# A chunked recurrence in 64-token chunks, two side by side, in a one-layer language model tower

## The chip, the cores and the metric

The kernel runs on one core of one Trainium2 chip, and it is written directly for the five engines: PE (TensorE, matrix multiplications, with its weight loads shown apart as PEld), DVE (VectorE), ACT (ScalarE), POOL (GpSimd) and SP (SyncE, which only issues transfers here). Each engine executes its own list of instructions strictly in the order written, and engines wait for each other by semaphores. The metric is the device time of one execution in microseconds (us).

## The reference

32 sequences ("batches" below) of 512 tokens go through three layers. The middle one is the one that changes.

```python
h = _L0_tok_ref(x, ...)                       # hashed embedding rows, times a matrix
h = h + _L0_attn_ref(_layernorm(h), ...)      # gated recurrence, 8 heads
h = h + _L0_ffn_ref(_layernorm(h), ...)       # mixture of 8 experts, top 2, between two sigmoid layers
```

The recurrence, for each head (16 key numbers, 32 value numbers), runs over the tokens:

```python
def step(carry, inp):
    C, n, m = carry
    q_t, k_t, v_t, i_t, f_t = inp
    m_new = jnp.maximum(f_t + m, i_t)
    f_act = jnp.exp(f_t + m - m_new)
    i_act = jnp.exp(i_t - m_new)
    C = f_act[..., None, None] * C + i_act[..., None, None] * (k_t[..., :, None] * v_t[..., None, :])
    n = f_act[..., None] * n + i_act[..., None] * k_t
    num = jnp.einsum('bhk,bhkv->bhv', qs, C)
    denom = jnp.maximum(jnp.abs(jnp.einsum('bhk,bhk->bh', qs, n)), jnp.exp(-m_new)) + 1e-06
    h_t = num / denom[..., None]
```

Both kernels compute it in chunks. Inside a chunk, the scores of all pairs of tokens (q times k) are multiplied by a decay matrix W, which is exp of a difference of gate sums and zero for future tokens, and then by the values ("P times V"). What comes from earlier chunks is q times the state C ("inter product"), and each chunk adds an update k times v to the state.

## The kernel before

A batch passes through five groups of parts, named by a letter: h (embedding, projections, gates and their scans), c (recurrence), t (its output projection and the next layer norm), f (first half of the expert layer and the routing), x (the 16 expert chunks and the decoder), l (last layer norm and store). The work is software-pipelined over batches by a table written out by hand: for each engine, `ORDER` lists the parts of one step in the order in which the engine executes them, and `AHEAD` says which batch each letter works on. In step b, h is on batch b+3 (its rows are gathered) or b+2, c on b+1, t and f on b, x on b-1 and l on b-2. Steps -3 to 2 and the last five are written out, those between are a loop of two steps. So parts of five batches lie between each other on every engine, and a part that waits holds up everything that is listed behind it on its engine.

The parts that matter here, with their lines:

- PE: `t_y` (L1089, output projection), `x_exp` (L1141 and L1142, an expert chunk's first product, in two passes), `x_sec` (L1153, its second product, 64 output columns a chunk, two chunks side by side), `c_s` (L1048, scores: keys of 64 rows, 512 columns, two row halves at once), `c_u` (L1054, state update), `c_int` (L1060, inter product), `c_head` (L1072, P times V: for each head 128 columns of weights and 33 columns of data), `t_xnT` (L1097), `c_hoT` (L1082), `x_dec` (L1169), `h_sg` (L1023) and `h_ex` (L1031).
- DVE: `x_exp` (L909, takes an expert chunk out of PSUM; PE's next but one `x_exp` waits for it), `c_p` (L726, scores times decay), `c_u` (L743 to L749), `c_int` and `c_num` (L734, L757, L760), `l_norm` (L939), `l_sum` (L945), `t_y` (L821), `t_st` (L827), `t_xn` (L841), `h_F`, `h_G` and `h_ex` (L692 to L718, gate scans on 8 partitions).
- ACT: `c_exp` (L529, the exponential of W), `h_ex` (L521 to L523) and others.
- POOL: `h_wv` (L425), `l_st` (L449), `c_mask` (L433, puts a large number on future tokens in W), `l_gain` (L453 and L455, gain and offset of the last layer norm, each on 128 by 1024 numbers).
- SP: `c_gw` loads the gate sums, broadcast to 128 partitions, from DRAM into W, one of four chunks at a time.

The chunk is 128 tokens, so that there are four a batch, and the state is handed from one to the next in `cbd`.

## Time and profile before

| | |
|---|---|
| median of 3 runs | 2406.91 us (2402.11 to 2409.84) |
| the profiled execution | 2406.47 us, its span 2404.6 us |
| PE busy | 2250.5 us, 94% |
| DVE busy | 1901.7 us, 79% |
| ACT busy | 974.4 us, 41% |
| POOL busy | 705.8 us, 29% |
| mean granted clock of PE | 0.972 |

The span is what the profile covers; the time has 1.9 us more around it. Matmuls are pipelined, so that PE's busy time is the time in which at least one ran, and the mean of one is longer than the distance between two. A matmul on 32-bit numbers is two instructions in the trace, one weight load and one matmul for each of two passes. Idle time of an engine is put down to the engine that released it last.

### The profile page before, as it was taken

The numbers are of one execution on the slowest core, as the hardware profiler recorded it, in microseconds if no ns is written. First come the engines' busy times: TensorE is split into PE (matmuls) and PEld (weight loads), VectorE is DVE, ScalarE is ACT, GpSimd is POOL, SyncE is SP. The second block draws the span as 40 slices with busy tenths as digits, with TensorE's granted clock in tenths as the row PEclk, the third lists the DMA queues.
The fourth block names the chain that finished last, engine by engine and source line by source line (L and its number), as shares of the span: only waits on it lengthen the run. The fifth ranks groups of instructions, "written<-read, shape, count | busy, mean of one in ns | idle before, by whom it ended". The sixth has DMA issues, their size and how long they took to land.

```text
span 2404.6 us, 38406 instructions
## 1 busy us (share of the span) xinstructions
PE 2250.5 (94%) x10819; PEld 1514.8 (63%) x10819; DVE 1901.7 (79%) x4969; ACT 974.4 (41%) x2401; POOL 705.8 (29%) x748
## 2 busy tenths in 40 slices
PE   3778999999999999999999999999999999999986
PEld 2555666666666666666666666666666666666653
DVE  3467888888888888888888888888888887888853
ACT  0343444434444443444444344444434444443420
POOL 1222332323333232333323233332223333222211
PEclk8578999999999999999999999999999999999998
DMA  3112122112221211222121122222112221211211
GB/s 87 40 40 76 67 76 76 54 58 84 84 83 67 75 57 54 84 84 84 66 84 53 48 84 84 84 69 81 59 43 84 84 84 67 83 58 45 80 50 57
DMA packets 51273, 166.58 MB, mean 69 GB/s; under 512 B 8256, under 2 KB 27464, under 8 KB 46928
## 3 DMA queue, kind: packets, MB, share of 16 engines
q1 hardware_dynamic: 47056, 157.01, 18.5%
q0 software_dynamic: 4096, 8.40, 1.2%
q14 instruction: 99, 0.81, 0.1%
q8 instruction: 22, 0.36, 0.1%
HBM read 147.56 MB, written 17.83 MB: 69 GB/s over the span
## 4 chain that ended last, share of the span: by engine, by line
PE 76%; DVE 14%; issue 6%; SPq 1%; POOL 1%; DMA 1%; ACT 1%; DVEq 0%; POOLq 0%; ACTq 0%
PE Y L1153 11%; PE X L1072 9%; PE Y L1169 6%; PE X L1048 6%; PE Y L1141 6%; PE X L241 5%; PE X L242 5%; PE X L243 5%; PE X L1113 4%; PE Y L1142 4%; PE X L1089 3%; PE X L1060 3%; PE X L1054 3%; DVE hid L909 2%; PE Y L1149 1%
## 5 line engine op out<-in xcount | busy, mean ns | idle before, releaser
L529 ACT ACTIVATE W<-W,acol 128x128 f32<-128x128 f32 x1024 | 313.5, 388 | 599.8 <-POOL W L433 599.8
L909 DVE SCALAR_TENSOR_TENSOR hid<-Y,be1n,gb 128x512 f32<-128x512 f32 x512 | 372.7, 744 | 65.1 <-PE Y L1142 62.3
L1072 PEld LDWEIGHTS X<-vh,W 128*128 128x128 f32 x2048 | 294.8, 195 | 92.1 <-DVE W L726 33.4
L1072 PE MATMUL X<-vh,W 128*128 128x33 f32 x2048 | 283.1, 267 | 14.0 <-DVE W L726 14.0
L1153 PE MATMUL Y<-hid,we 128*64 128x512 f32 x1024 | 277.0, 619 | 1.7 <-DVE hid L909 1.7
L1141 PE MATMUL Y<-conth,we 128*128 128x512 f32 x512 | 245.8, 480 | 27.5 <-DVE hid L909 26.7
L1169 PE MATMUL Y<-decw,hid 128*128 128x256 f32 x1024 | 231.3, 379 | 1.6 <-ACT hid L567 1.6
L433 POOL TENSOR_SCALAR_AFFINE_SELECT W<-W 128x1024 f32<-128x1024 f32 x128 | 140.9, 1100 | 302.4 <-DMA W<-gd 302.3
L1169 PEld LDWEIGHTS Y<-decw,hid 128*128 128x128 f32 x1024 | 189.8, 190 | 25.7 <-ACT hid L567 2.4
L1142 PE MATMUL Y<-contl,we 128*128 128x512 f32 x512 | 203.4, 397 | 0.0
L439 POOL TENSOR_TENSOR rs<-vareps,mhalf 128x4 f32<-128x4 f32 x32 | 32.3, 1008 | 582.0 <-DVE vareps L802 582.0
L726 DVE TENSOR_TENSOR W<-X,W 128x512 f32<-128x512 f32 x256 | 166.9, 683 | 34.1 <-PE X L1048 25.2
L398 POOL DMA_INDIRECT e<-in_emb,idxs x128 | 145.1, 1134 | 58.4 <-issue 31.0
L477 ACT ACTIVATE hh<-X 128x256 f32<-128x256 f32 x128 | 49.4, 386 | 258.8 <-PE X L243 258.8
L1141 PEld LDWEIGHTS Y<-conth,we 128*128 128x128 f32 x512 | 98.1, 192 | 88.7 <-DVE hid L909 52.8
L1048 PE MATMUL X<-qbd,kT 64*128 64x512 f32 x512 | 150.1, 664 | 1.3 <-ACT qbd L504 1.3
L653 DVE COPY kg<-X 128x400 f32<-128x400 f32 x128 | 73.0, 570 | 77.7 <-PE X L243 77.7
L425 POOL TENSOR_TENSOR wv<-vh,exs 128x264 f32<-128x264 f32 x96 | 57.8, 630 | 239.7 <-ACT dcol L523 239.7
L1089 PE MATMUL X<-woutT,hoT 128*128 128x256 f32 x512 | 127.1, 392 | 0.0
L548 ACT ACTIVATE sp<-X,encb 128x512 f32<-128x512 f32 x128 | 85.0, 693 | 86.8 <-PE X L243 86.8
L1113 PE MATMUL X<-sp,s2cwh 128*128 128x512 f32 x256 | 115.3, 593 | 1.6 <-ACT sp L548 1.6
L1153 PEld LDWEIGHTS Y<-hid,we 128*64 128x64 f32 x1024 | 50.7, 135 | 102.0 <-issue 68.7
(214 smaller groups left out, 4605.7 us busy)
## 6 DMA issues: line engine op xcount, KB each, us to landing
W<-gd SPq DMA_DIRECT2D x128, 512.0 KB, 3.5
gb<-gs SPq DMA_DIRECT2D x32, 2048.0 KB, 8.9
out<-z SPq DMA_DIRECT2D x32, 512.0 KB, 3.3
e<-in_emb,idxs POOLq DMA_INDIRECT x128, 2.8
W<-in_we SPq DMA_DIRECT2D x2, 512.0 KB
gb<-in_wall SPq DMA_DIRECT2D x1, 784.0 KB
hid<-in_encw SPq DMA_DIRECT2D x1, 512.0 KB
we<-in_we SPq DMA_DIRECT2D x1, 512.0 KB
```

The costliest lines, as they stand in the source:

```text
L398: pool.indirect_dma_start(out=e[:, u, c, :], out_offset=None, in_=A["emb"], in_offset=bass.IndirectOffsetOnAxis(ap=idxs[:, u, c:c + 1].bit ...
L529: ins = act.activation(W[:, c % 2, h * P:(h + 1) * P], W[:, c % 2, h * P:(h + 1) * P], ACT.Exp, bias=acol[:, c, h:h + 1], scale=-1.0)
L726: dve.tensor_tensor(W[:, c % 2, w], X[j][:], W[:, c % 2, w], ALU.mult).then_inc(p_ok.sem, 1)
L909: dve.scalar_tensor_tensor(out=hid[:, ch % 4, :], in0=Y[ch % 2][:], scalar=be1n[:, ch:ch + 1], in1=gb[:, ch // 2, :], op0=ALU.max, op1=ALU ...
L1048: mm(X[j][:], kT[rows, c * P:(c + 1) * P], qbd[rows, :, c * P:(c + 1) * P], start=True, stop=True).then_inc(s_t.sem, 1)
L1072: ins = mm(X[2][:, h * DV1:(h + 1) * DV1], W[:, c % 2, h * P:(h + 1) * P], vh[:, c, h, :], start=True, stop=True)
L1089: ins = mm(X[3 + j][:, c * D:(c + 1) * D], hoT[:, k, (2 * j + c) * P:(2 * j + c + 1) * P], woutT[:, k, :], start=k == 0, stop=k == 1)
L1113: ins = mm(X[3][:], s2cwh[:, k, :], sp[:, k, :], start=k == 0, stop=k == 3)
L1141: mm(Y[ch % 2][:], w, conth[:], start=True, stop=False)
L1142: mm(Y[ch % 2][:], w, contl[:], start=False, stop=True).then_inc(w1_t.sem, 1)
L1153: mm(Y[2][x:x + M, :], we2[:, ch, :], hid[:, ch % 4, :], start=ch == 1, stop=j == NCH // 2 - 1).then_inc(w2_t.sem, 1)
L1169: ins = mm(Y[j][:, c * D:(c + 1) * D], hid[:, k, t:t + P], decw[:, k, :], start=k == 0, stop=k == 3)
```

## The change

The recurrence now works in chunks of 64 tokens (`L = 64`), of which two lie side by side: an index c still counts four pairs, and r = 0 or 1 is the half. What each engine does for it changes as follows.

- PE scores and updates (`c_us`, instead of `c_s` and `c_u`): for each of the four pairs, four score products of 64 by 64 with 256 columns and four (in the last pair two) updates of 132 columns, each on a quarter of the array.
- PE inter product and P times V (`c_int`, `c_head`): two inter products of 264 columns, one for each half of the output partitions, and onto the same PSUM bank, without being started anew, for each head two products with 64 columns of weights and 33 of data. The values are stored twice, with the other half's rows zero (`vh[:, r]`).
- DVE: `c_p` is one instruction of 512 numbers a pair instead of two; `c_int` and `c_num` are gone from DVE; `c_u` is seven instructions of 132 numbers that write the states `cst`.
- POOL: `c_mask` is an addition of 512 numbers, `c_bd` spreads each state over the heads' blocks (seven times 264 numbers), `c_qd` multiplies the queries by their decay (512 numbers), `h_vh` writes both halves, `h_wv` is two small and one large multiplication.
- ACT: `c_exp` is on 64 instead of 128 columns a head, `c_num` takes the numerators out of PSUM, and `h_dec` makes the decay of the queries, which goes through DRAM (`h_dw`, `c_dr` on SP).
- Gates: on 32 partitions (chunk and head) by 128 tokens. The scan within half chunks needs no carry; the carry over the eight chunks goes through two small products on PE (`h_carry` before `c_hoT`, `h_back` after `x_dec0`), with DVE parts between them.
- SP: W is loaded once a batch in two portions of two pairs.

The table of parts is written anew for all engines. The first step that has all parts is shown here, b = 2, as the program lists it with its waits.

GpSimd, from the end of step 1 into step 2 (L453 and L455 are `l_gain`, L449 is `l_st`, L433 `c_mask`). Before:

```order
L425 TENSOR_TENSOR wv<-vh,exs 128x264 [waits u_t,vh_ok,exs_ok]
L425 TENSOR_TENSOR wv<-vh,exs 128x264 x2
L449 TENSOR_TENSOR rs<-vareps,mhalf 128x4 [waits tn_ok,st4]
L433 AFFINE_SELECT W<-W 128x1024 [waits gw_in]
L453 TENSOR_TENSOR z<-z,lng 128x1024 [waits tn_ok]
L455 TENSOR_TENSOR z<-z,lnb 128x1024 [waits gg_ok]
L433 AFFINE_SELECT W<-W 128x1024 [waits gw_in] x2
L444 TENSOR_TENSOR rs<-vareps,mhalf 128x4 [waits xn_ok,st3]
L433 AFFINE_SELECT W<-W 128x1024 [waits gw_in]
```

And now (L529 and L531 are `l_gain`, L525 `l_st`, L495 `c_mask`, L508 `c_bd`, L502 `c_qd`, L483 to L487 `h_wv`):

```order
L483 TENSOR_TENSOR wv<-exs,rs 128x32 [waits u_t,exs_ok]
L485 TENSOR_TENSOR wq<-wv,rs 128x32 [waits wv_ok]
L487 TENSOR_TENSOR wv<-v,wq 128x32x32 [waits wv_ok]
L495 TENSOR_TENSOR W<-W,future 128x512 [waits gw_in]
L508 TENSOR_TENSOR cbd<-cst,blockmask 128x264 [waits int_t,cst_ok]
L502 TENSOR_TENSOR qd<-qT,decT 128x512 [waits int_t,qT_ok,dr_in]
L525 TENSOR_TENSOR rs<-vareps,mhalf 128x4 [waits tn_ok,st4]
L495 TENSOR_TENSOR W<-W,future 128x512 [waits gw_in]
L508 TENSOR_TENSOR cbd<-cst,blockmask 128x264 [waits int_t,cst_ok] x2
L529 TENSOR_TENSOR z<-z,lng 128x1024 [waits tn_ok]
L531 TENSOR_TENSOR z<-z,lnb 128x1024 [waits gg_ok]
L495 TENSOR_TENSOR W<-W,future 128x512 [waits gw_in]
```

Ahead of `l_gain` now stand one mask more, the query decay and three of the state spreads, each of which waits for its state (`cst_ok`).

VectorE, the first half of step 2. Before (L909 `x_exp`, L726 `c_p`, L945 `l_sum`, L821 `t_y`):

```order
L909 SCALAR_TENSOR_TENSOR hid<-Y,be1n,gb 128x512 [waits dec_t,gb_in,w1_t] x2
L909 SCALAR_TENSOR_TENSOR hid<-Y,be1n,gb 128x512 [waits w2_t,gb_in,w1_t] x2
L726 TENSOR_TENSOR W<-X,W 128x512 [waits dm_ok,s_t] x2
L743 TENSOR_TENSOR cbd<-X,blockmask 128x264 [waits int_t,u_t]
L909 SCALAR_TENSOR_TENSOR hid<-Y,be1n,gb 128x512 [waits w2_t,gb_in,w1_t] x2
L945 TENSOR_TENSOR z<-z,h 128x1024 [waits gg_ok]
L757 COPY num<-X 128x264 [waits num_t]
L821 TENSOR_TENSOR h<-X,hh 128x512 [waits out_ok,y_t]
L726 TENSOR_TENSOR W<-X,W 128x512 [waits dm_ok,s_t] x2
L734 TENSOR_TENSOR tmpI<-X,exs 128x264 [waits num_ok,int_t]
L821 TENSOR_TENSOR h<-X,hh 128x512 [waits out_ok,y_t]
```

And now (L1009 `x_exp`, L860 `c_u`, L848 `c_p`, L1045 `l_sum`, L921 `t_y`):

```order
L1009 SCALAR_TENSOR_TENSOR hid<-Y,be1n,gb 128x512 [waits dec_t,gb_in,w1_t]
L1009 SCALAR_TENSOR_TENSOR hid<-Y,be1n,gb 128x512 [waits w2_t,gb_in,w1_t]
L860 SCALAR_TENSOR_TENSOR cst<-cst,dcol,X 128x132 [waits cst_ok,s_t,u_t] x2
L1009 SCALAR_TENSOR_TENSOR hid<-Y,be1n,gb 128x512 [waits w2_t,gb_in,w1_t] x2
L1045 TENSOR_TENSOR z<-z,h 128x1024 [waits gg_ok]
L921 TENSOR_TENSOR h<-X,hh 128x512 [waits out_ok,y_t]
L848 TENSOR_TENSOR W<-X,W 128x512 [waits dm_ok,u_t,s_t]
L1009 SCALAR_TENSOR_TENSOR hid<-Y,be1n,gb 128x512 [waits w2_t,gb_in,w1_t]
L921 TENSOR_TENSOR h<-X,hh 128x512 [waits out_ok,y_t]
L860 SCALAR_TENSOR_TENSOR cst<-cst,dcol,X 128x132 [waits cst_ok,s_t,u_t] x2
L1009 SCALAR_TENSOR_TENSOR hid<-Y,be1n,gb 128x512 [waits w2_t,gb_in,w1_t] x2
```

`l_sum` stands behind the second and third `c_u` and ahead of the second `c_p`. Before, two `c_p` stood in each of the two places.

TensorE, from the second scores on. Before (L1048 scores, L1060 inter product, L1072 heads, L1141 and L1142 `x_exp`, L1153 `x_sec`, L1054 update):

```order
L1141 MATMUL Y<-conth,we 128x512 [waits hid_ok]
L1142 MATMUL Y<-contl,we 128x512
L1072 MATMUL X<-vh,W 128x33
L1048 MATMUL X<-qbd,kT 128x512 [waits p_ok,cbd_ok]
L1048 MATMUL X<-qbd,kT 128x512
L1060 MATMUL X<-cbd,qT 128x264 [waits num_ok,cbd_ok]
L1153 MATMUL Y<-hid,we 64x512 [waits hid_ok]
L1153 MATMUL Y<-hid,we 64x512
L1054 MATMUL X<-wv,kg 128x264 [waits p_ok,wv_ok]
L1072 MATMUL X<-vh,W 128x33 [waits tmpi_ok,vh_ok,p_ok]
```

And now (L1160 and L1166 `c_us`, L1183 heads, L1252 and L1253 `x_exp`, L1264 `x_sec`, L1173 inter product; the third group of heads follows the row after the next `x_exp`):

```order
L1160 MATMUL X<-wv,kg 64x132 [waits cst_ok,p_ok]
L1160 MATMUL X<-wv,kg 64x132 x3
L1166 MATMUL X<-qbd,kT 64x256 x4
L1183 MATMUL X<-vh,W 64x33 x8
L1252 MATMUL Y<-conth,we 128x512 [waits hid_ok]
L1253 MATMUL Y<-contl,we 128x512
L1252 MATMUL Y<-conth,we 128x512 [waits hid_ok]
L1253 MATMUL Y<-contl,we 128x512
L1264 MATMUL Y<-hid,we 64x512 [waits hid_ok]
L1264 MATMUL Y<-hid,we 64x512
L1173 MATMUL X<-cbd,qd 64x264 [waits num_ok,qd_ok,cbd_ok]
L1173 MATMUL X<-cbd,qd 64x264
```

The updates of a pair stand directly before its scores, and both ahead of the second half of the heads of the pair before.

The core of the diff (the rest are shapes, constants that are prepared once, and semaphores):

```diff
         kT = sb("kT", [P, S])
-        vh = sb("vh", [P, NT, NH, DV1])
-        wv = sb("wv", [P, NT - 1, NH, DV1])
+        vh = sb("vh", [P, 2, NT, NH, DV1])
+        wv = sb("wv", [P, NT, NH, DV1])
+        wq = sb("wq", [P, NT, NH])
+        rsr = sb("rsr", [P, 2, NT])
...
+                "x_sec1 x_exp5 c_us1 c_head4 c_head5 c_head6 c_head7 x_exp6 x_exp7 "
+                "x_sec2 c_int1 x_exp8 c_head8 c_head9 c_head10 c_head11 x_sec3 x_exp9 c_us2 c_head12 c_head13 "
...
             "pool": order(
-                "l_st c_mask0 l_gain c_mask1 c_mask2 t_st c_mask3 c_norm h_st h_vh g_rows h_wv"),
+                "c_mask0 c_bd1 c_qd l_st c_mask1 c_bd2 c_bd3 l_gain c_mask2 c_bd4 c_bd5 t_st c_mask3 c_bd6 c_bd7 c_norm h_st h_vh g_rows h_wv"),
...
+            def c_dr(b, u, half):
+
+                sp_.wait_ge(dw_in.sem, dw_in.at(b, 64))
+                sp_.sem_inc(passed, 1)
+                sp_.wait_ge(qd_ok.sem, qd_ok.at(b, 0))
+                sp_.sem_inc(passed, 1)
+                sp_.dma_start(decT[:], gdec.rearrange("h d p t -> (h d) (p t)")).then_inc(dr_in.sem, 16)
+
+            def c_gw(b, u, half, k):
+
+                if k == 0:
                     sp_.wait_ge(gd_in.sem, gd_in.at(b, 16))
                     sp_.sem_inc(passed, 1)
                 else:
-                    sp_.wait_ge(gw_in.sem, gw_in.at(b, 16 * c))
+                    sp_.wait_ge(gw_in.sem, gw_in.at(b, 32))
                     sp_.sem_inc(passed, 1)
-                sp_.wait_ge(num_t.sem, num_t.at(b, max(c - 1, 0)))
-                sp_.sem_inc(passed, 1)
-                sp_.dma_start(W[:, c % 2, :], gd[c].rearrange("h t -> (h t)").unsqueeze(0).broadcast_to((P, NH * P))).then_inc(gw_in.sem, 16)
+                if not (isinstance(b, int) and b < 1):
+                    sp_.wait_ge(num_t.sem, num_t.at(b - 1, 4 * k + 4))
+                    sp_.sem_inc(passed, 1)
+                for r in range(2):
+                    src = gd[r, 2 * NH * k:2 * NH * (k + 1), :].rearrange("q t -> (q t)").unsqueeze(0).broadcast_to((L, 2 * NH * L))
+                    sp_.dma_start(W[r * L:(r + 1) * L, 2 * k:2 * k + 2, :].rearrange("p c n -> p (c n)"), src).then_inc(gw_in.sem, 16)
 
...
+                pool.tensor_tensor(wv[:, :, :, DV], exs[:, 1], bc(rs[:, u, :], (P, NT, NH)), ALU.mult).then_inc(wv_ok.sem, 1)
+                pool.wait_ge(wv_ok.sem, wv_ok.at(b, 1))
+                pool.tensor_tensor(wq[:], wv[:, :, :, DV], bc(rs[:, u, :], (P, NT, NH)), ALU.mult).then_inc(wv_ok.sem, 1)
+                pool.wait_ge(wv_ok.sem, wv_ok.at(b, 2))
+                pool.tensor_tensor(flat[:, :, 0:DV], v[:].rearrange("p c (h d) -> p (c h) d", d=DV),
+                                   bc(wq[:].rearrange("p c h -> p (c h)"), (P, NG, DV)), ALU.mult).then_inc(wv_ok.sem, 1)
...
-                pool.affine_select(out=r, in_=r, compare_op=ALU.is_ge, fill=far, base=0,
-                                   pattern=[[0, NH], [1, P]], channel_multiplier=-1).then_inc(masked.sem, 1)
+                r = W[:, c, :].rearrange("p (h t) -> p h t", t=L)
+                pool.tensor_tensor(r, r, bc1(future[:], (P, NH, L)), ALU.add).then_inc(masked.sem, 1)
+
+            def c_qd(b, u, half):
+
+                pool.wait_ge(dr_in.sem, dr_in.at(b, 16))
+                pool.wait_ge(qT_ok.sem, qT_ok.at(b, 1))
+                pool.wait_ge(int_t.sem, int_t.at(b, 0))
+                pool.tensor_tensor(qd[:], qT[:], decT[:], ALU.mult).then_inc(qd_ok.sem, 1)
+
+            def c_bd(b, u, half, s):
+
+                pool.wait_ge(cst_ok.sem, cst_ok.at(b, s))
+                pool.wait_ge(int_t.sem, int_t.at(b, 2 * ((s - 4) // 2) + 2 if s > 4 else 0))
+                pool.tensor_tensor(cbd[:, slot(s)].rearrange("p (g n) -> p g n", n=HW), bc1(cst[:, s - 1], (P, 2, HW)),
+                                   blockmask[:].rearrange("p h d -> p (h d)").rearrange("p (g n) -> p g n", n=HW),
+                                   ALU.mult).then_inc(cbd_ok.sem, 1)
 
...
+            def h_G(b, u, half):
+
+                dve.wait_ge(back_t.sem, back_t.at(b, 1))
+                every = X[2][0:NG, 160:160 + 2 * NT].rearrange("q (c r) -> q r c", r=2)
+                dve.tensor_tensor(mi4[:], every, bc1(chunkmask[:], (NG, 2, NT)), ALU.mult).then_inc(scan.sem, 1)
...
+            def c_p(b, u, half, c):
+                dve.wait_ge(s_t.sem, s_t.at(b, 4 * c + 4))
+                dve.wait_ge(u_t.sem, u_t.at(b, min(4 * c + 4, 14)))
+                dve.wait_ge(dm_ok.sem, dm_ok.at(b, c + 1))
+                w = W[:, c, :].rearrange("p (j n) -> p j n", j=2)
+                dve.tensor_tensor(w, X01[:, :, 0:4 * L], w, ALU.mult).then_inc(p_ok.sem, 1)
+
+            def c_u(b, u, half, c):
...
+            def h_carry(b, u, half):
+
+                pe.wait_ge(scan.sem, scan.at(b, 5))
+                pe.wait_ge(qT_ok.sem, qT_ok.at(b, 1))
+                pe.sem_inc(passed, 1)
+                mm(X[2][0:NH, 128:128 + 4 * NT], chunksum[:], cr[:].rearrange("q k c r -> q (k c r)"),
+                   start=True, stop=True).then_inc(carry_t.sem, 1)
+
+            def h_back(b, u, half):
+
+                pe.wait_ge(scan.sem, scan.at(b, 8))
+                pe.sem_inc(passed, 1)
+                mm(X[2][0:NG, 160:160 + 2 * NT], chunksel[:], mst[:, 0:2 * NT], start=True, stop=True).then_inc(back_t.sem, 1)
 
...
+            def c_us(b, u, half, c):
 
                 if c == 0:
+                    pe.wait_ge(wv_ok.sem, wv_ok.at(b, 3))
                     pe.wait_ge(qbd_ok.sem, qbd_ok.at(b, 4))
...
-                   start=True, stop=True).then_inc(u_t.sem, 1)
+                    pe.wait_ge(cst_ok.sem, cst_ok.at(b, 2 * c))
+                    pe.wait_ge(p_ok.sem, p_ok.at(b, c))
+                pe.sem_inc(passed, 1)
+                for r in range(2 if c < NT - 1 else 1):
+                    rows = slice(r * L, (r + 1) * L)
+                    for g in range(2):
+                        half_k = slice(CK - CO + g * M, CK - CO + (g + 1) * M)
+                        mm(X[r][g * M:(g + 1) * M, 4 * L:4 * L + HW], kg[rows, c, half_k],
+                           wv[rows, c, 4 * g:4 * g + 4].rearrange("p h d -> p (h d)"), start=True, stop=True).then_inc(u_t.sem, 1)
+                for r in range(2):
+                    t = slice(c * P + r * L, c * P + (r + 1) * L)
+                    for j in range(2):
...
             def c_int(b, u, half, c):
-                pe.wait_ge(cbd_ok.sem, cbd_ok.at(b, c))
+                pe.wait_ge(cbd_ok.sem, cbd_ok.at(b, 2 * c + 1))
+                pe.wait_ge(qd_ok.sem, qd_ok.at(b, 1))
                 pe.wait_ge(num_ok.sem, num_ok.at(b, c))
-                mm(X[2][:, 0:NH * DV1], qT[:, c * P:(c + 1) * P], cbd[:].rearrange("p h d -> p (h d)"),
-                   start=True, stop=True).then_inc(int_t.sem, 1)
+                for r in range(2):
+                    mm(X[2][r * L:(r + 1) * L, 0:NH * DV1], qd[:, c * P + r * L:c * P + (r + 1) * L], cbd[:, slot(2 * c + r)],
+                       start=True, stop=False).then_inc(int_t.sem, 1)
 
...
-                    ins.then_inc(num_t.sem, 1)
+                for r in range(2):
+                    ins = mm(X[2][r * L:(r + 1) * L, h * DV1:(h + 1) * DV1], W[:, c, h * L:(h + 1) * L], vh[:, r, c, h, :],
+                             start=False, stop=h == NH - 1)
+                    if h == NH - 1:
+                        ins.then_inc(num_t.sem, 1)
```

## Rows read from the trace of the kernel before

**Rows 1.** The page's first part: busy time, share, instructions.
```profile
PE 2250.5 (94%) x10819; PEld 1514.8 (63%) x10819; DVE 1901.7 (79%) x4969; ACT 974.4 (41%) x2401; POOL 705.8 (29%) x748
```

**Rows 2.** Windows: stretch, busy per engine, granted clock; then one line's instances.
```profile
600.00:1882.60 1282.60, 1254.84 (x6158) 850.28 (x6157) 1080.10 (x2843) 558.66 (x1377) 405.16 (x426) 1.00 0.21 73
...
L1031 PE MATMUL X<-ident,ex x128: 250/252/437, 75.6 to 2234.8; 104*128 104x104 f32 x128
```

**Rows 3.** Groups by form, PE and PEld: busy us, mean ns, idle before.
```profile
L1072 PE MATMUL X<-vh,W 128*128 128x33 f32 x2048 | 283.1, 267 | 14.0 <-DVE W L726 14.0
L1048 PE MATMUL X<-qbd,kT 64*128 64x512 f32 x512 | 150.1, 664 | 1.3 <-ACT qbd L504 1.3
L1054 PE MATMUL X<-wv,kg 128*128 128x264 f32 x192 | 69.9, 447 | 4.5 <-DVE W L726 4.5
...
L1153 PEld LDWEIGHTS Y<-hid,we 128*64 128x64 f32 x1024 | 50.7, 135 | 102.0 <-issue 68.7 <-DVE hid L909 30.8
...
L963 PEld LDWEIGHTS X<-halves,gb 128*64 128x64 f32 x16 | 0.9, 222 | 0.2 <-issue 0.2
```

**Rows 4.** Timeline of PE: start us, us, what; the program's start, then steady state.
```profile
26.51 1.02 PE L963 MATMUL X<-halves,gb 128*64 128x1 f32 x16
...
1205.07 0.48 PE L1141 MATMUL Y<-conth,we 128*128 128x512 f32 x1
...
1205.61 0.97 PE L1072 MATMUL X<-vh,W 128*128 128x33 f32 x8
1206.52 1.08 PE L1153 MATMUL Y<-hid,we 128*64 128x512 f32 x4
1207.53 0.41 PE L1072 MATMUL X<-vh,W 128*128 128x33 f32 x2
```

**Rows 5.** Groups by form, POOL.
```profile
L453 POOL TENSOR_TENSOR z<-z,lng 128x1024 f32<-128x1024 f32 x32 | 76.2, 2381 | 37.0 <-DVE z L939 37.0
L455 POOL TENSOR_TENSOR z<-z,lnb 128x1024 f32<-128x1024 f32 x32 | 75.5, 2359 | 2.5
...
L425 POOL TENSOR_TENSOR wv<-vh,exs 128x264 f32<-128x264 f32 x96 | 57.8, 630 | 239.7 <-ACT dcol L523 239.7
```

**Rows 6.** Groups by form, DVE.
```profile
L909 DVE SCALAR_TENSOR_TENSOR hid<-Y,be1n,gb 128x512 f32<-128x512 f32 x512 | 372.7, 744 | 65.1 <-PE Y L1142 62.3
L726 DVE TENSOR_TENSOR W<-X,W 128x512 f32<-128x512 f32 x256 | 166.9, 683 | 34.1 <-PE X L1048 25.2 <-ACT W L529 7.6
...
L945 DVE TENSOR_TENSOR z<-z,h 128x1024 f32<-128x1024 f32 x32 | 38.9, 1215 | 4.9 <-POOL z L455 4.9
```

**Rows 7.** Timeline of DVE in one step.
```profile
1207.40 1.40 DVE L827 BATCH_NORM_STATS2 bst<-h 128x6 f32<-128x256 f32 x4
...
1209.57 0.75 DVE L909 SCALAR_TENSOR_TENSOR hid<-Y,be1n,gb 128x512 f32<-128x512 f32 x1
...
1213.04 2.16 DVE L841 TENSOR_SCALAR hm<-h,mv,rs 128x256 f32<-128x256 f32 x4
```

**Rows 8.** Timelines around the start of the next step: PE, then ACT, POOL, DVE.
```profile
1255.72 1.99 PE L1089 MATMUL X<-woutT,hoT 128*128 128x256 f32 x8
...
1256.94 0.17 ACT L523 ACTIVATE dcol<-X 128x4 f32<-128x4 f32 x1
...
1259.11 1.04 POOL L449 TENSOR_TENSOR rs<-vareps,mhalf 128x4 f32<-128x4 f32 x1
1260.13 1.08 POOL L433 TENSOR_SCALAR_AFFINE_SELECT W<-W 128x1024 f32<-128x1024 f32 x1
...
1260.26 2.07 DVE L939 TENSOR_SCALAR z<-z,mvf,rs 128x256 f32<-128x256 f32 x4
```

**Rows 9.** Timelines where the scan begins: DVE, then PE.
```profile
1245.12 0.68 DVE L900 COPY gT<-X 8x512 f32<-8x512 f32 x1
...
1246.31 1.03 PE L1082 MATMUL X<-ident,hm 128*128 128x128 f32 x8
```

**Rows 10.** Timeline of PE around 2030 us; in brackets idle before, and releaser.
```profile
2030.54 0.50 PE L1141 MATMUL Y<-conth,we 128*128 128x512 f32 x1 [1.02 <-DVE hid L909]
...
2033.27 0.80 PE L1141 MATMUL Y<-conth,we 128*128 128x512 f32 x1
```

335 lines of the change are left out of this document (182 added, 153 removed), and 20 rows, old and new, of the table ORDER.

## The prediction

> **What bounds the kernel now.** I read the page's busy shares first, then windows over the steady stretch, the groups by form for each engine, and the timelines of one step. PE is busy for 94% of the span and DVE for 79% [rows 1]. Between 600 and 1882.6 us PE is busy for 1254.84 of 1282.6 us at a granted clock of 1.00 [rows 2]. `h_ex` runs once a batch, first at 75.6 and last at 2234.8 us [rows 2]: 2159.2 / 31 = 69.65 us a batch, of which PE idles 27.8 / (1282.6 / 69.65) = 1.5 us. So a batch costs what PE needs, and what PE waits for is small: DVE's `x_exp` above all. POOL, busy 29%, waits most of the time.
>
> **What PE saves.** Per batch, by path cost and not by mean duration:
>
> - P times V: eight records (four heads, two passes each) start at 1205.61 and the next group at 1206.52 [rows 4], 0.114 us each; 64 a batch are 7.3 us. After: 128 records with 64 columns of weights, in pairs on the two halves of the output. Two halves do run together in this kernel: in `x_sec` four records take 1.01 us (1206.52 to 1207.53) [rows 4]. The same form as the new one is L963: 16 records in 1.02 us [rows 4], 0.128 a pair, in which a load took 222 ns where the same load takes 135 in steady state [rows 3]. Bounds for a pair are 0.128 (as it stands) and 0.057 (half of 0.114, since half the columns are loaded). I take 0.065, near the lower end, because L963 ran when loads were slow: 64 x 0.065 = 4.2, saved 3.1 us. At the upper end it is 8.2, and 0.9 are lost.
> - Scores: 150.1 us / 32 = 4.7 a batch [rows 3], two row halves of 512 columns at once. After: four quarters of 256 columns at once, half of it and a little for entering and leaving another tiling: 2.6. Saved 2.1; between 0 (quarters do not overlap more than halves) and 2.4.
> - Updates: 69.9 / 32 = 2.2 for three of 264 columns [rows 3]; after, 14 of 132 columns, four at once, 1.1. Saved 1.1. The inter product's two halves of 264 columns together are one before; there are four instead of three: even with what is saved in transposes for the gates.
> - More changes between tilings: -0.5.
>
> Sum: 5.8 us a batch off PE. If PE stayed the bound in 30 steps that hold all parts, the profiled execution (2406.47, span 2404.6, half a microsecond below the median 2406.91) would become 2406.5 - 174 = 2232.
>
> **What PE then waits for.** The new table moves waits in front of things that PE needs. I walked one step from PE's `t_y0` (time 0, 1255.72 in rows 8), taking every instruction's end as the later of its engine's last end and what it waits for. Durations: `x_exp` 0.54 on PE (1205.07 to 1205.61), `x_sec` 1.0 [rows 4]; on DVE `x_exp` 0.74, 0.68 for 512 numbers from PSUM (`c_p`, `t_y`), `l_sum` 1.2 [rows 6], `l_norm` 2.1 [rows 8], `t_st` 2.2 (1207.40 to 1209.57), `t_xn` 2.2 [rows 7]; on POOL 0.63 for 264 numbers, 2.4 for 1024, so 1.2 for 512 [rows 5]; 1.0 for a power [rows 8]. Not shown is `c_u` with 132 numbers from PSUM: between 0.15 and 0.68, I take 0.35, since it has a quarter of `c_p`'s columns and a fixed part.
>
> 1. `c_us0`: ACT has `exs` at 1.4 (1257.11) [rows 8]. POOL's `h_wv` follows: two small ones 0.5, one of 1024 numbers 2.4; all three are now needed: 4.3. PE is there after `t_y0` (1.7) and two `x_exp` (1.1) at 2.8. **Stall 1.6.**
> 2. `x_exp4` needs DVE's `x_exp2`, behind `l_norm`, which needs POOL's `l_st`. Before, `l_st` ran at 1259.11, ahead of the mask [rows 8]. Now POOL has `c_mask0` (to 5.5), `c_bd1` (waits for `c_u0`, 5.5, to 6.2), `c_qd` (7.4), `l_st` (8.4); DVE `l_norm` 10.5, `x_exp2` 11.3. PE (`c_us0` to 5.1, `t_y1` 6.7, `x_exp2`, the bias product 1.0, `x_sec0`, `x_exp3`) is there at 10.0. **Stall 1.3.**
> 3. The second pair's heads need `c_p1`. PE ends `c_us1` at 15.3. From there: `c_u2` 0.35, POOL `c_bd3` 0.63, `l_gain` 2.38 + 2.36, DVE `l_sum` 1.2, `t_y0` 0.65, `c_p1` 0.65: 8.2 us. PE has beside it heads 0.5, `x_exp6` and 7 1.1, `x_sec2` 1.0, `c_int1` 0.5, `x_exp8` 0.55: 3.65. **Stall 4.6**, the largest; nothing else that PE has is listed before these heads.
> 4. After `c_us2` (26.7): `c_u4`, `x_exp8` and 9, `c_p2`, `t_st`, `x_exp10` are 0.35 + 1.4 + 0.65 + 2.2 + 0.75 = 5.35 on DVE before PE may begin `x_exp12`; PE has 3.1. **Stall 2.2** (in two pieces).
> 5. After `c_us3` (35.5): `c_u6` 0.35, `c_p3` 0.65, `x_exp12` 0.74, `t_xn` 2.2 are 3.9 on DVE before `t_xnT`; PE has four heads, 0.5. **Stall 3.3.**
> 6. `h_carry` stands before `c_hoT` and needs five DVE operations after the gT copy, which ends at 1245.80, 0.5 us before PE comes to `c_hoT` at 1246.31 [rows 9]. On 256 and 128 numbers I take 0.25, 0.5, 0.3, 0.5, 0.2 and 0.25 for the gaps: 2.0. **Stall 1.5.** `h_back` stands behind `x_dec0`, 3.4 us later, and finds its scan ready; DVE waits for it, but its `c_hoT` and `x_dec` still end before PE needs them.
>
> Sum 14.5. Of the 1.5 us that PE idles now, about 0.9 lie at the same `x_exp` and are not counted twice. A batch is 69.65 - 5.8 + 14.5 - 0.9 = 77.5 us, +7.8. DVE loses four of eight `c_p` (2.7 us a batch), `c_int`, `c_num` and most of its scans; POOL gains seven `c_bd` (4.4), `c_qd` (1.2) and a larger `h_vh` and `h_wv` [rows 5, 6]. None of the two fills up: the chain is made of engines that wait for each other in turn, so DVE's saving gives nothing back.
>
> 30 steps x 7.8 = 234; a few more preparations, 5; and the clock. After an idle of 1.02 us at 2029.5 PE's next `x_exp` but a few took 0.80 instead of 0.50 us, in a spell at the lower clock [rows 10]; each `x_exp` loses 0.3 to 0.5 us in it, and three passed, 1.3 us. With five stalls longer than that in a step I add 1 us a batch, 30. The sum: 2406.5 + 234 + 5 + 30 = 2675.
>
> **The rivals.**
>
> A. PE stays the bound, because POOL's chain is shorter than I walk: 2232, and 2395 at worst. For it: PE's work really falls by 5.8, and DVE and ACT have room. Against it: stall 3 alone has 4.74 us of `l_gain`, measured to 1% in every batch. It decides once the stalls sum to less than 5.8 + 0.9.
>
> B. The walk is right in kind and double in size, since a late PE lets the others catch up: half of the stalls, 7.3: 69.65 - 5.8 + 7.3 - 0.9 = 70.25, with the extras 2406.5 + 18 + 20 = 2445, and up to 2590. I walked forward from each stall, so little of this should remain.
>
> C. The clock stays at half for long spells, because each step now has five idle stretches of 1.3 to 4.6 us: each costs 1.3 us or more, 6.5 a batch instead of 1: 2675 + 165 = 2840. For it: 1.02 us of idle were followed by such a spell once; against it: stalls of 0.4 to 0.9 us come every step now and the clock is 1.00 [rows 2]. The Trainium skill (TensorE: Matmul & The Clock Gate, "Why this matters for your kernels") has the same direction: an idle stretch between bursts throws the engine back to the lower of its two clocks, 1.2 instead of 2.4 GHz.
>
> D. The pairs of P times V do not run at 0.065 but at 0.128 us. The sixteen heads outside stalls then take 32 x 0.063 = 2.0 us more a batch: 2675 + 60 = 2735. The Trainium skill speaks for such a floor: "TensorE: Matmul & The Clock Gate", section "Wait — 56ns, not 53.3ns?", says that with hardware decode off each matmul costs about 62 ns of the sequencer, which binds once the array's work is shorter; that is 0.124 a pair, and the sum by it 2730. L963 at 0.064 a record does not exclude it; no row of this trace shows 64-column loads at full clock with so few columns of data.
>
> That the change does not do what it says is no rival: the parts stand in the lists of the program as described.
>
> **Chances.** My forecast (2590 to 2760) 0.50; C 0.13; D within it or above, 0.07; B 0.12; A 0.18. Within 0.3%, which is about what a measurement here can tell from no change, lies only the seam of A and B: 0.03. Faster 0.18, slower 0.79. The range for 8 in 10 runs from B's lower end to C: 2440 to 2860. The forecast's own is 2590 to 2760.
>
> **What would show it.** In the profile after: PE busy near 78% and its group of heads with the longest idle before it, put down to DVE's `c_p`; POOL's `l_gain` released by its own `c_bd`, and DVE's `l_sum` idle before it by 4 us, put down to POOL; `t_xnT` idle by 3 us, put down to `t_xn`; the small product of `h_carry` idle by 1.5, put down to the scan; POOL's `wv` followed by an idle before `c_us0`. `h_ex` once in 77.5 us. For the saving: heads' busy time near 5 us a batch, scores near 2.6. The forecast is wrong if PE is busy above 90%, or if `l_sum` starts without waiting. If PE's records of `x_exp` have a mean well above 0.48 and 0.40 us, C holds.

## The result, and the profile after

The changed kernel takes 3101.42 us (median of 4 runs, 3091.92 to 3108.49) against 2406.95 for the one before: a ratio of 1.2885, 95% interval 1.2845 to 1.2926. The prediction was 2675 us with a range up to 2860. The sign was right, the size was not: 695 us were lost where 268 were forecast, and the time lies outside the range. The profiled execution has a span of 3099.0 us.

The page of the changed kernel first: busy times, the granted clock in 40 slices, and the chain that ended last (shares of the span by engine). Below them the stretch from 600 to 1900 us (busy time by engine, granted clock, DMA share, GB/s), and the instances of `h_ex`.

```profile
PE 2383.3 (77%) x14243; PEld 1458.2 (47%) x14243; DVE 1682.5 (54%) x4723; ACT 947.0 (31%) x2561; POOL 1029.0 (33%) x1166
...
PEclk8679989989989889888888989899898898889898
...
PE 30%; issue 29%; DVE 16%; POOL 10%; DMA 5%; SPq 3%; ACT 1%; DVEq 1%; POOLq 0%; ACTq 0%
...
600.00:1900.00 1300.00, 1021.12 (x6136) 624.17 (x6136) 720.40 (x2027) 409.87 (x1111) 447.34 (x501) 0.89 0.16 49
...
L1142 PE MATMUL X<-ident,ex x32: 247/248/423, 70.5 to 2901.0; 96*128 96x96 f32 x32
```

PE is busy 77% of the span, as forecast (78%), where it was 94% [rows 1]; but a share of busy time says nothing of the clock. In the steady stretch the mean granted clock is 0.89 where it was 1.00 [rows 2]. `h_ex` stands (2901.0 - 70.5) / 31 = 91.3 us apart on average, 93.9 in the steady middle, instead of 69.65. What PE waits for (us in total, times, longest):

```profile
PE Y L1252 <- DVE hid L1009: 202.0, 92, 5.9
PE X L1183 <- DVE W L848: 167.4, 30, 5.8
PE X L1208 <- DVE hm L941: 83.5, 32, 4.7
PE X L1160 <- POOL wv L487: 47.8, 31, 5.9
PE X L1241 <- DVE g L994: 35.8, 30, 3.6
...
PE Y L269 <- ACT hid L652: 22.0, 29, 0.8
PE Y L269 <- DVE oTl L1014: 19.8, 31, 1.4
```

The first five rows are the waits at `x_exp`, the heads, `t_xnT`, `c_us0` and the transposes of the gates; the last two are at `x_c2s`. One step on PE, around its two largest waits (start, us, what, idle before it), and the same stretch in windows, with PE's clock behind POOL's column:

```profile
1318.88 0.40 PE L1253 MATMUL Y<-contl,we 128*128 128x512 f32 x1
1324.19 0.80 PE L1252 MATMUL Y<-conth,we 128*128 128x512 f32 x1 [4.92 <-DVE hid L1009]
...
1340.76 1.07 PE L1183 MATMUL X<-vh,W 128*64 128x33 f32 x16 [5.77 <-DVE W L848]
1341.63 1.96 PE L1264 MATMUL Y<-hid,we 128*64 128x512 f32 x4
...
1348.85 1.08 PE L1264 MATMUL Y<-hid,we 128*64 128x512 f32 x4
```

```profile
1320.00:1324.00 4.00, 0.00 (x0) 0.00 (x0) 2.85 (x5) 1.92 (x9) 2.35 (x3) 0.85 0.09 19
1324.00:1328.00 4.00, 3.81 (x26) 2.13 (x26) 2.40 (x5) 0.40 (x2) 0.75 (x1) 0.50 0.00 0
1328.00:1332.00 4.00, 4.00 (x40) 1.78 (x36) 0.94 (x2) 0.39 (x1) 0.51 (x1) 0.79 0.00 0
```

PE idles from 1319.3 to 1324.2, and what follows runs at 0.50 (1.2 GHz) until about 1330. The same four records of `x_sec` take 1.96 us behind the second idle stretch and 1.08 seven microseconds later. Over sixteen steady batches, taking each PE record from its start to the next one's start and leaving idle time apart, a batch of 93.85 us is 20.3 us idle, 17.75 us of work at the lower level and 55.8 us at full clock. If every kind of record had the mean spacing that it has at full clock, the work would be 66.3 us. Before, the same count gives 1.5 idle and 68.5 of work, all at full clock. So the 23.8 us by which a batch is longer fall into three parts (between them they hold all of it, by the way they are counted):

| us a batch | predicted | measured |
|---|---|---|
| PE's work at full clock | -5.8 | -2.2 |
| idle of PE | +13.6 | +18.8 |
| lower clock | +1.0 | +7.2 |
| sum | +8.8 | +23.8 |

Now the idle at `x_exp4`, read backwards. DVE has `l_norm` (L1039) late, because POOL has `l_st` (L525) late; on POOL that stands behind `c_mask0` (L495), `c_bd1` (L508) and `c_qd` (L502). Timelines of POOL, of SP's queue, and of DVE:

```profile
1311.06 1.92 POOL L487 TENSOR_TENSOR wv<-v,wq 128x1024 f32<-128x1024 f32 x1
1316.91 1.27 POOL L495 TENSOR_TENSOR W<-W,future 128x512 f32<-128x512 f32 x1 [3.93 <-DMA W<-gd]
1318.13 0.75 POOL L508 TENSOR_TENSOR cbd<-cst,blockmask 128x264 f32<-128x264 f32 x1
1318.84 1.27 POOL L502 TENSOR_TENSOR qd<-qT,decT 128x512 f32<-128x512 f32 x1
1320.07 1.05 POOL L525 TENSOR_TENSOR rs<-vareps,mhalf 128x4 f32<-128x4 f32 x1
...
1336.97 1.26 POOL L495 TENSOR_TENSOR W<-W,future 128x512 f32<-128x512 f32 x1
```

```profile
1308.35 3.12 SPq L371 DMA_DIRECT2D gdec<-dec  x4
1312.28 1.14 SPq L394 DMA_DIRECT2D W<-gd  x2
1314.59 0.34 SPq L379 DMA_DIRECT2D decT<-gdec  x1
```

```profile
1321.15 2.33 DVE L1039 TENSOR_SCALAR z<-z,mvf,rs 128x256 f32<-128x256 f32 x4 [6.00 <-POOL rs L525]
...
1337.05 2.27 DVE L1045 TENSOR_TENSOR z<-z,h 128x1024 f32<-128x1024 f32 x1 [4.17 <-POOL z L531]
```

POOL is free at 1313.0 and waits 3.93 us for W's load, which SP issues only at 1312.28, behind the decay row's four transfers, and these wait for ACT to finish the row (3.1 us a batch) and take 3.1 us to issue. My walk had `c_mask0` start at once. And `l_sum` (L1045) takes 2.27 us, not 1.2.

### The profile page after: what moved, and what is told of

The parts are those of the page before. It is cut to its first block, busy times and chain, and to the rows that moved or that the text cites. A ratio compares the mean times of both kernels' runs of the same rounds, so it can differ in the third digit from the quotient of the medians.

```text
span 3099.0 us, 46582 instructions
## 1 busy us (share of the span) xinstructions
PE 2383.3 (77%) x14243; PEld 1458.2 (47%) x14243; DVE 1682.5 (54%) x4723; ACT 947.0 (31%) x2561; POOL 1029.0 (33%) x1166
## 4 chain that ended last, share of the span: by engine, by line
PE 30%; issue 29%; DVE 16%; POOL 10%; DMA 5%; SPq 3%; ACT 1%; DVEq 1%; POOLq 0%; ACTq 0%
PE Y L1264 5%; PE Y L1280 4%; SPq L371 3%; DMA W<-gd 3%; PE Y L1252 2%; POOL z L529 2%; POOL z L531 2%; DVE z L1045 2%; PE X L1183 2%; PE X L269 2%; PE X L270 2%; PE X L271 2%; PE X L1224 2%; POOL W L495 2%; DVE hid L1009 2%
## 5 line engine op out<-in xcount | busy, mean ns | idle before, releaser
L609 ACT ACTIVATE W<-W,acol 128x64 f32<-128x64 f32 x1024 | 258.5, 335 | 677.2 <-POOL W L495 677.2
L1252 PE MATMUL Y<-conth,we 128*128 128x512 f32 x512 | 289.9, 566 | 205.2 <-DVE hid L1009 202.0
L1009 DVE SCALAR_TENSOR_TENSOR hid<-Y,be1n,gb 128x512 f32<-128x512 f32 x512 | 372.8, 745 | 56.8 <-PE Y L1253 51.9
L508 POOL TENSOR_TENSOR cbd<-cst,blockmask 128x264 f32<-128x264 f32 x224 | 167.4, 748 | 570.9 <-DVE cst L860 558.1
L1264 PE MATMUL Y<-hid,we 128*64 128x512 f32 x1024 | 343.1, 755 | 2.5 <-DVE hid L1009 2.4
L1183 PE MATMUL X<-vh,W 128*64 128x33 f32 x4096 | 194.8, 248 | 167.4 <-DVE W L848 167.4
L1252 PEld LDWEIGHTS Y<-conth,we 128*128 128x128 f32 x512 | 108.9, 213 | 453.3 <-DVE hid L1009 270.7
L1183 PEld LDWEIGHTS X<-vh,W 128*64 128x64 f32 x4096 | 175.4, 166 | 262.8 <-DVE W L848 182.2
L860 DVE SCALAR_TENSOR_TENSOR cst<-cst,dcol,X 128x132 f32<-128x132 f32 x192 | 66.7, 347 | 383.4 <-PE X L1166 383.4
L1253 PE MATMUL Y<-contl,we 128*128 128x512 f32 x512 | 225.8, 441 | 0.0
L495 POOL TENSOR_TENSOR W<-W,future 128x512 f32<-128x512 f32 x128 | 162.2, 1267 | 127.8 <-DMA W<-gd 127.8
L1039 DVE TENSOR_SCALAR z<-z,mvf,rs 128x256 f32<-128x256 f32 x128 | 71.6, 620 | 181.8 <-POOL rs L525 181.8
L474 POOL TENSOR_SCALAR vh<-v,rs,rsr 128x256 f32<-128x256 f32 x256 | 142.2, 569 | 8.0 <-POOL rsr L469 8.0
L1200 PE MATMUL X<-woutT,hoT 128*128 128x256 f32 x512 | 132.6, 404 | 13.9 <-issue 13.1
L1045 DVE TENSOR_TENSOR z<-z,h 128x1024 f32<-128x1024 f32 x32 | 69.4, 2169 | 126.5 <-POOL z L531 126.5
```

Of the source, the lines that this page charges most:

```text
L474: pool.tensor_scalar(vh[:, r, c, :, 0:DV], v[:, c, :].rearrange("p (h d) -> p h d", d=DV), rs[:, u, c:c + 1], rsr[:, r, c:c + 1], ALU.mult ...
L495: pool.tensor_tensor(r, r, bc1(future[:], (P, NH, L)), ALU.add).then_inc(masked.sem, 1)
L508: pool.tensor_tensor(cbd[:, slot(s)].rearrange("p (g n) -> p g n", n=HW), bc1(cst[:, s - 1], (P, 2, HW)), blockmask[:].rearrange("p h d -> ...
L609: ins = act.activation(W[:, c, h * L:(h + 1) * L], W[:, c, h * L:(h + 1) * L], ACT.Exp, bias=acol[:, c, h:h + 1], scale=-1.0)
L1009: dve.scalar_tensor_tensor(out=hid[:, ch % 4, :], in0=Y[ch % 2][:], scalar=be1n[:, ch:ch + 1], in1=gb[:, ch // 2, :], op0=ALU.max, op1=ALU ...
L1045: dve.tensor_tensor(z[:], z[:], h2[:, u], ALU.add).then_inc(out_ok.sem, 1)
```

## The experiments

The ratios are to the kernel before, measured beside each run (2405 to 2407 us). All but e5 are edits of the changed kernel; their savings are against its 3101.42.

**e1, e2, e3: the two waits on POOL.** The first moves `l_st` to the front, the second `l_gain` ahead of the two `c_bd`, the third both.

```diff
-"c_mask0 c_bd1 c_qd l_st c_mask1 c_bd2 c_bd3 l_gain c_mask2 ..."
+"l_st c_mask0 c_bd1 c_qd c_mask1 c_bd2 c_bd3 l_gain c_mask2 ..."   e1
+"c_mask0 c_bd1 c_qd l_st c_mask1 l_gain c_bd2 c_bd3 c_mask2 ..."   e2
+"l_st c_mask0 c_bd1 c_qd c_mask1 l_gain c_bd2 c_bd3 c_mask2 ..."   e3
```

> The changed kernel with one move on POOL: l_st stands ahead of c_mask0 instead of behind c_mask0, c_bd1 and c_qd. After, PE idles 4.9 us a batch at x_exp4, behind l_norm, behind l_st, behind c_mask0, which itself waits 3.9 us for the DMA of W. Theory 1 (POOL's queue holds l_st back, and the clock is at its lower level for some 6.8 us behind each such idle stretch): the idle stretch falls to about 1 us, its spell at the lower clock goes (about 3 us), so 7 us a batch: 2890 us, between 2860 and 2930. Theory 2 (what really comes late is W and the decay row from DRAM: c_p0 and c_int0 need them at once): the wait moves a few instructions on, to c_int0 or the first heads, and stays above 3 us: 3040 us or more. Theory 3 (the clock does not follow the idle stretches): the idle goes, the clock does not: about 2980 us.

> The changed kernel with one move on POOL: l_gain (4.7 us) ahead of c_bd2 and c_bd3 instead of behind them. l_norm is ready 1 us after c_mask1, and POOL idles 4.2 us there. Theory 1 (step 3 of the prediction: l_sum and with it c_p1 and the second pair's heads wait for l_gain): the 5.8 us before the heads go whole and their spell at the lower clock too; c_bd2 is about 1.6 us later, which costs PE nothing: 8 to 9 us a batch, 2840 us, between 2800 and 2890. Theory 2 (the two engines' chain is long anyway, and c_bd2 1.6 us later moves the wait to c_us1 or c_int1): less than half of it, 2980 us or more. Theory 3 (clock not bound to the stretch): about 2930 us.

> Both moves of the two runs beside it. If the stretches are independent, what each saves adds up: about 2640 us by theory 1, and the mean granted clock is 0.97 or more. If only one of them can be taken away because the chain of engines is as long as the step, the sum of the two savings is missed by more than a third, 2800 us or more.

Measured: e1 2905.2 us (ratio to before 1.2077, 1.2045 to 1.2109), e2 2897.1 (1.2042, 1.2012 to 1.2072), e3 2721.9 (1.1311, 1.1284 to 1.1338). The waits of PE in e1, in e2, and the steady stretch of e3:

```profile
PE X L1183 <- DVE W L848: 172.0, 53, 5.8
...
PE Y L1252 <- DVE hid L1009: 66.9, 66, 2.3
```

```profile
PE X L1183 <- DVE W L848: 30.1, 30, 1.0
```

```profile
600.00:1900.00 1300.00, 1104.17 (x7100) 685.23 (x7098) 811.76 (x2340) 471.61 (x1281) 528.74 (x578) 0.96 0.18 57
```

In e1 the wait at `x_exp` falls from 202.0 to 66.9 us and the time by 196; in e2 the wait at the heads from 167.4 to 30.1 and the time by 204. Each move gives back 135 to 137 us of waiting and 60 to 70 more. Those are the clock: work at the lower level falls from 17.75 us a batch to 10.6 in e1, 10.8 in e2 and 6.5 in e3. The two savings add up to 400, measured 380. So they are nearly independent. Theory 1 holds for the mechanism in all three, less well for the size: e2 ends 7 us above its range, and e3, forecast at 2640 us and a mean clock of 0.97 or more, took 82 us more at 0.942, mostly because each move alone had brought less than forecast. What is missing between 400 and 380 us is a wait that neither move has alone, the inter product for the later `c_bd`:

```profile
PE X L1173 <- POOL cbd L508: 35.4, 29, 1.8
```

In e1 no new wait appeared at `c_int0` beyond some 0.5 us a batch (28.0 us in all, 10.5 in the changed kernel), so W and the decay row were late for `l_st`, not for the recurrence itself.

**e4: `l_sum` and POOL.** `c_mask2` stands behind `c_bd4` instead of ahead of it.

> The changed kernel with c_mask2 behind c_bd4 on POOL, so that nothing of POOL's runs while DVE's l_sum does. l_sum takes 2.27 us after and 1.2 before, and it begins 0.08 us after POOL's next operation of 1.26 us has begun. Theory 1 (DVE's operation with two inputs in SBUF waits until POOL's running operation has ended): l_sum takes 1.2 us again, the idle before the second pair's heads falls from 5.8 to 4.7: 3070 us. Theory 2 (l_sum is slow for another reason, such as its operands' place): l_sum stays at 2.27, the time at 3100 us.

Measured: 3057.9 us (1.2695, 1.2662 to 1.2729). The group of `l_sum` in the changed kernel, then in e4 (busy us, mean ns, idle before):

```profile
L1045 DVE TENSOR_TENSOR z<-z,h 128x1024 f32<-128x1024 f32 x32 | 69.4, 2169 | 126.5 <-POOL z L531 126.5
```

```profile
L1045 DVE TENSOR_TENSOR z<-z,h 128x1024 f32<-128x1024 f32 x32 | 39.2, 1224 | 126.4 <-POOL z L531 126.4
```

The same operation behind the same wait takes 1224 instead of 2169 ns once POOL's next one is gone: in the step above `l_sum` ends 1.09 us after POOL's add has ended, about its own time. `l_norm` at 1321.15 shows it too, though it reads one tile only: 2.33 us with POOL's next mask add begun straight after the 1320.07 row, 1.62 us in e1, where POOL does nothing beside it; the first of its four instructions takes 1.36 instead of 0.40. The Trainium skill (SBUF — State Buffer, "SBUF: two separate sides") has this rule: DVE and GpSimd share one pair of ports under an exclusive lock, taken for example by a DVE operation with two inputs in SBUF against a GpSimd operation that reads SBUF, and the later one blocks for the whole instruction. By that rule, the trace agrees: in the step above the two overlap by 1.18 us, and `l_sum` takes 1.05 longer than alone. The time fell by 43 us, 13 more than 32 times 0.95; that rest was not taken apart.

**e7: the order of the loads on SP.** The load of W's first half stands ahead of the decay's four transfers.

```diff
-"c_gw0 c_dr c_gw1 f_gs l_store f_gates h_gd h_dw"
+"c_dr c_gw1 f_gs l_store f_gates h_gd h_gw0 h_dw"    h_gw0: c_gw0 of the next batch, one step sooner
```

> The changed kernel with the load of W's first half (c_gw0) ahead of the four transfers of the decay row (h_dw) on SP, instead of behind them. After, c_mask0 on POOL waits 3.9 us for this load, and l_st, l_norm and x_exp4 stand behind it. Theory 1 (the prediction missed that the decay's transfers, 3.1 us of issuing, delay W's load): W is there some 4 us earlier, x_exp4's idle falls from 4.9 to 1 or 2 us: 2900 to 2950 us. Theory 2 (c_qd, which stands ahead of l_st as well, waits for the decay row's own way through DRAM, which lands near 1318 in the step where W lands at 1316.9): less than 1 us a batch is gained: 3070 to 3100 us.

Measured: 3090.6 us (1.2842, 1.2821 to 1.2864): theory 2. POOL in e7:

```profile
1021.07 1.27 POOL L495 TENSOR_TENSOR W<-W,future 128x512 f32<-128x512 f32 x1 [0.36 <-DMA W<-gd]
...
1025.92 1.28 POOL L502 TENSOR_TENSOR qd<-qT,decT 128x512 f32<-128x512 f32 x1 [2.78 <-DMA decT<-gdec]
```

The wait for W is gone (0.36 us), and `c_qd` waits 2.78 us for the decay row instead. SP issues W's load 3.8 us after the write of the gate sums (L361) instead of 7.6. Two paths through DRAM stand in front of `l_st`; making one faster gives 11 us, taking `l_st` out of their way gives 196.

**e5, e6, e9: is it idleness that lowers the clock?** e5 is the kernel before with twelve `bn_stats` more on DVE ahead of `t_xn`. e6 and e9 are the changed kernel with products for PE to do in its two largest waits:

```diff
+for _ in range((11, 14)[k]):      # e6: (20, 24)
+    mm(X[2][:, 288:512], ident[:], woutT[:, 0, 0:224], start=k == 0, stop=k == 0)
-"... x_exp3 x_exp4 ... c_int1 x_exp8 c_head8 ..."
+"... x_exp3 c_fill0 x_exp4 ... c_int1 x_exp8 c_fill1 c_head8 ..."
```

> The kernel before (all its tilings of 128) with twelve further bn_stats of 256 numbers on DVE ahead of t_xn, into a tile that nothing reads: by 0.35 us each about 4.2 us in which DVE does nothing that PE waits for, in front of t_xn and t_xnT. The question is only what the clock does. Theory 1 (an idle stretch of PE by itself throws the clock to its lower level, whatever the tilings): PE idles about 4 us at one place in every step, the records of x_exp behind it are at 0.8 instead of 0.5 us, the mean clock falls to 0.94 to 0.96, and a batch costs the stretch and about 3 us more: some 7 us, 2620 us. Theory 2 (the lower clock of the changed kernel comes from its tilings of 64 columns and rows): the clock stays at 0.97, a batch costs the stretch alone: 2530 us.

> The changed kernel with products that nothing reads, in a part of the bank X2 that is free: 20 of 128 by 224 ahead of x_exp4 and 24 ahead of the second pair's heads, some 4 and 5 us of work, put where PE idles 4.9 and 5.8 us for other engines. The waits stay, only PE is not idle in them. Theory 1 (it is the idleness that lowers the clock): the two spells at the lower level go, clock 0.94 or more, and x_exp and x_sec behind them take full speed: 5 to 6 us a batch less with more work done, 2930 us. Theory 2 (the clock is lowered for another reason, or the end of the waits moves with PE's work): no gain, 3100 us or more, since the added products cost time wherever the wait was shorter than they are.

> The run with products that nothing reads again, with 11 and 14 of them instead of 20 and 24: each turned out to be two records of 0.19 us, so the 44 were 16.7 us of work for 10.7 us of waits, and the clock stayed up (0.954) while the time rose to 3168 us. Now 4.2 us stand in the stretch of 4.9 us ahead of x_exp4 and 5.3 us in that of 5.8 us ahead of the heads. Theory 1 (idleness alone lowers the clock): the same mean clock of about 0.95, and the time falls by the two spells, 5 us a batch: 2950 us, between 2920 and 3000. Theory 2 (the spells cost little, since what runs in them has slack behind it): 3060 us or more at the higher clock.

Measured: e5 2562.8 us (1.0652, 1.0631 to 1.0673), mean clock 0.939; e6 3168.4 (1.317, 1.3148 to 1.3192), 0.954; e9 2985.3 (1.2408, 1.2369 to 1.2446), 0.949. PE in e5, and windows of that stretch (PE busy, clock, DMA):

```profile
1204.56 1.13 PE L1051 MATMUL X<-qbd,kT 64*128 64x512 f32 x4
...
1213.00 2.08 PE L1051 MATMUL X<-qbd,kT 64*128 64x512 f32 x4 [2.85 <-DVE tmpU L747]
```

```profile
1209.00:1213.00 4.00, 1.15 (x9) 0.78 0.00 0
1213.00:1217.00 4.00, 4.00 (x11) 0.50 0.00 0
```

In e5 the 4.0 us on DVE became 2.85 us of idle on PE, at the scores and not at `t_xnT`, and behind it the clock is at 0.50 with the tilings of 128: four records of the scores take 2.08 us there, 1.13 a few microseconds before. The batch is 5.1 us longer, 2.4 by idle and 2.7 by the clock. The time is nearer to the forecast of theory 2, but only because the stretch is shorter than I had put it; what the theories differ in, the clock, is theory 1's. e6 was mis-sized by me (44 products are 88 records, 16.7 us a batch) and its time says little, yet the clock rose while more work was done. e9, with 9.5 us of added work a batch, is 116 us faster than the changed kernel: idle 11.4 us a batch, lower level 6.8 instead of 17.75. The work that nobody needs pays for itself. Idleness alone brings the lower level where all tilings are of 128 (e5), and filling it takes the lower level away (e9): so the idleness is the cause.

**e8, e10, e11, e12: how far the order decides.** The operations of the changed kernel in other orders on all engines; none is added or left out (e11 and e12 take `l_gain` apart into its two). The orders were found by walking the waits as the prediction did, with the durations of the trace after, one part moved at a time. From e8 to e10 only `f_gT` moves:

```diff
-pe  "... h_gates x_c2s1 x_c2s2 x_c2s3 h_k f_gT x_dec0 h_carry c_hoT ..."      e8
+pe  "... h_gates x_c2s1 x_c2s2 f_gT x_c2s3 h_k x_dec0 h_carry c_hoT ..."      e10
-dve "... f_top f_gate h_q c_norm h_F f_gT h_m ..."
+dve "... f_top f_gate f_gT h_q c_norm h_F h_m ..."
```

The order of POOL, and what moved most on PE, in e11:

```diff
-pool "c_mask0 c_bd1 c_qd l_st c_mask1 c_bd2 c_bd3 l_gain c_mask2 c_bd4 c_bd5 t_st c_mask3 c_bd6 c_bd7 ..."
+pool "l_st c_mask0 c_mask1 l_gain0 c_qd c_bd1 l_gain1 c_mask2 c_bd2 c_bd3 c_bd4 c_bd5 c_mask3 t_st c_bd6 c_bd7 ..."
-pe   "... x_exp4 c_int0 c_head0 ... c_us1 ... x_sec2 c_int1 x_exp8 c_head8 ..."
+pe   "... x_exp4 c_us1 x_sec1 x_exp5 x_exp6 c_int0 c_head0 ... x_exp8 c_us2 x_sec3 x_exp9 c_int1 c_head8 ..."
```

> The changed kernel with the same operations on the same engines, in another order on all of them, found by walking the program's waits with the durations of the trace after: l_st first and l_gain behind c_mask1 on POOL, c_p1 ahead of l_sum on DVE, the products of the recurrence spread between x_exp, c_norm, t_xn and the scan placed so that PE is late for each. Nothing is added or left out. Theory 1 (PE really has less to do, 66.3 us a batch at the full clock against 68.1 to 68.5 before, and only the order hid it): stalls of 1 to 2.5 us are left, the clock is 1.00 in the steady stretch, a batch takes 67.5 to 69 us: 2290 to 2370 us, faster than before. Theory 2 (the stalls move on to other places, since POOL's and DVE's chain is as long as the step): above 2450 us. Theory 3 (waits too short to show as idle make up the saving, as in x_exp, where 0.675 us pass instead of 0.578): about 2400 us, no different from before.

> The reordered run again, with one thing moved: the transposes of the gates and their copy (f_gT) stand three places earlier on PE and three on DVE. The reordered run missed its forecast (2484 us for 2290 to 2370) by two waits that its profile puts to issue: PE stands 4.6 to 5.1 us at t_y, once in two batches, where the loop jumps back, and 2 to 3 us at c_int0. Theory 1 (the program's code is fetched by the same 16 DMA engines, behind the 2 MB load of the gates, which in the reordered run is still under way from 1212 to 1218 when the loop jumps at 1216, and the decay row queues behind it as well): with the gates 2 to 3 us sooner each of the two waits loses about that: 2.5 us a batch, 2400 us, between 2370 and 2430; PE itself waits 1.5 us more for the gates. Theory 2 (a jump costs 5 us whenever PE is not waiting anyway): no gain, 2480 us or a little more for the wait at the gates.

> The changed kernel's operations in a further order, found by the same walk over the waits once it held two more things, the jump's fetch behind the gates' load and the decay row behind it too; l_gain is split into its two operations, which stand apart on POOL. c_int0 stands behind three x_exp more, so that the decay row is there. Theory 1 (the walk now holds what decides): 68 to 69 us a batch with the clock at 1.00: 2300 to 2360 us. Theory 2 (other fetches, contention and the clock take back what the order gives): 2400 us or more.

> A second such order, with x_exp0 ahead of t_y0 and the heads of two chunks drawn together later in the step. By the same walk 68.5 us a batch, of which 1.6 us in two batches are the jump: 2300 to 2360 us if the walk holds, 2400 us or more if not. The two orders differ most in how much work stands between the gates' copy and the jump, so if only one is fast, that is where to look.

Measured: e8 2483.6 us (1.0319, 1.0305 to 1.0333), e10 2457.2 (1.0213, 1.0192 to 1.0233), e11 2356.0 (0.9784, 0.976 to 0.9808), e12 2405.4 (0.9994, 0.9976 to 1.0013). By its number e8 is theory 2's. A batch of it is 73.4 us: 64.9 of work counted at full clock, 5.5 idle and 3.0 by the lower clock. Its two largest waits are put to issue, that is, to nothing the profile can name. Below are these waits of PE, the start of the gates' load on SP, windows of PE around a loop jump (busy, clock, DMA share, GB/s), the waits of e10, and what the pages of the kernel before and of the changed one count on the queue that fetches instructions (packets, MB, share):

```profile
PE X L1173 <- issue: 60.9, 20, 6.6
PE X L1200 <- issue: 58.1, 12, 5.1
```

```profile
1211.56 0.34 SPq L409 DMA_DIRECT2D gb<-gs  x1
```

```profile
1212.00:1216.00 4.00, 4.00 (x21) 1.00 0.88 328
1216.00:1221.00 5.00, 0.02 (x1) 0.98 0.66 218
```

```profile
PE X L1241 <- DVE g L994: 51.5, 32, 3.7
PE X L1173 <- issue: 40.2, 22, 6.1
...
PE X L1200 <- issue: 26.9, 12, 2.6
```

```profile
q8 instruction: 22, 0.36, 0.1%
```

```profile
q8 instruction: 137, 2.24, 0.3%
```

Twelve times, once in two batches where the loop jumps back, PE stands 4.6 to 5.1 us at `t_y0` (L1200). The 2 MB load of the gates is under way when that wait begins: the DMA engines are 0.88 busy in the 4 us before and 0.66 in the wait. In the changed kernel the jump came after most of that load, and the waits at the same place are 13.1 us in all, most of them 0.7 to 1.2. In e10, with the gates' load 2 to 3 us sooner, this wait halved, 58.1 to 26.9.

What ends it stands in the DMA packets of the traces. Queue 8 fetches PE's instructions: its packets rise from 137 to 166 in e6, which adds products on PE alone, and stay at 22 in e5, which adds instructions on DVE alone. At each of the 60 jumps with this wait (the changed kernel, e8, e10, e11 and e12, twelve each) a block of 16 KiB on this queue has landed 1.5 to 1.9 us before PE goes on. In e8 it lands 3.0 to 3.5 us after the wait has begun, in e10 0.3 to 1.0 after, in the changed kernel before it (but for one). So PE waits at the jump for its own instructions. The kernel before has no such wait: between 400 and 2200 us it fetched 4 blocks on this queue, the changed kernel 85. The Trainium skill (Runtime: NRT & Kernel Launch, "Instruction fetch mechanics") has the rule: each engine fetches its instructions in 16 KiB blocks through a DMA queue of its own, in sequence, and a taken branch to a page that it does not hold at that moment forces a fetch before it can go on. By that rule, the trace agrees at every jump. That the gates' load holds the block back is what e8 against e10 suggests; no run changed that alone.

The other wait, at `c_int0` (L1173), is POOL's, though it is put to issue. In all 20 cases of e8 and all 22 of e10 PE goes on 0.10 us after `c_qd` (L502) has ended. One of them in e8, POOL and then PE:

```profile
1302.16 1.26 POOL L502 TENSOR_TENSOR qd<-qT,decT 128x512 f32<-128x512 f32 x1
```

```profile
1303.53 1.15 PE L1173 MATMUL X<-cbd,qd 128*64 128x264 f32 x4 [2.84 <-issue]
```

POOL was late there by 3.3 us of waiting for W's load. In e10 this wait lost a third, 60.9 to 40.2, but PE itself now waits 51.5 us for the gates, so 26 us are left of the gain where I had expected 80. The direction is theory 1's.

e11 is 2.2% faster than the kernel before (1.9 to 2.4), inside its forecast. The first lines of its page and its waits of PE:

```profile
PE 2141.1 (91%) x14243; PEld 1388.3 (59%) x14243; DVE 1637.3 (70%) x4723; ACT 951.0 (40%) x2561; POOL 1040.4 (44%) x1166
...
PEclk8788999999999999999999999999999999999998
```

```profile
PE X L1162 <- issue: 30.5, 17, 2.4
PE X L1202 <- issue: 30.0, 12, 3.0
```

It has 3.3 us of idle, 2.85 at the lower level and 62.8 at full clock, a batch of 68.9 us; counted at full clock its work is 64.4 us, 4.1 below the kernel before. So the new form of the recurrence does save PE work. Whether the kernel before would gain as well from an order found in this way was not tried. Of the two waits the second is the jump; the first (L1162, `c_us1`) ends in all 17 cases 0.10 us after DVE's `c_p0`.

e12 missed its forecast of 2300 to 2360 us and ends level with the kernel before, at 4.4 us of idle and 3.8 at the lower level. The jump, where I had said to look, is not what sets it apart: it costs 32.2 us in e12 and 30.0 in e11. e12 waits 35.6 us where e11 waits 6.1, for DVE ahead of `h_gates` (L1109); the rest was not taken apart.

## Why the prediction was right or wrong

- **The sign, and that waits in front of PE decide**: right. Each wait that I named is there, at its instruction, but for one. Two steps failed: the clock, which I priced at 1 us a batch and which took 7.2, and the waits, 13.6 forecast and 18.8 measured, of which the one at `x_exp4` went furthest wrong.
- **What PE saves**, 5.8 forecast, 2.2 measured. The pair of P times V was right: at full clock a record takes 36 ns, a pair 0.072 us (0.065 taken). Wrong was what I subtracted it from: 64 times 0.114 is a stretch without other work; over the steady batches the heads took 6.6 us before, not 7.3, and take 4.65 after: 1.9, not 3.1. Scores save 1.9 (2.1 forecast), updates 0.7 (1.1). I had costed the inter product's four instead of three at nothing; they cost 0.5. And I did not see `x_exp`: its two records follow each other in 0.675 us instead of 0.578 at full clock, 1.5 us a batch. In the new list `x_exp` often stand side by side; that DVE's `hid` sets that pace is my reading, and since 0.61 to 0.62 are left in e8 and e11 it is not the whole of it; no run isolates it.
- **Stall 1**, `c_us0` behind `h_wv`: 1.6 forecast, 47.8 / 31 = 1.5, in the steady batches 1.3. Right.
- **Stall 2**, `x_exp4`: 1.3 forecast, 4.9 measured. Of the waits this one failed most. I let `c_mask0` begin when POOL was free. Its input comes through DRAM, and SP issues it behind four transfers of the decay row that the change adds and that take 3.1 us to issue. I counted POOL's instructions one by one and SP's not at all, though the order of SP's list stood beside them. e1 shows the price, 196 us; e7 shows that the decay row itself would have cost nearly the same.
- **Stall 3**, the second pair's heads: 4.6 forecast, 5.8 measured; the chain `c_bd3`, `l_gain`, `l_sum`, `c_p1` was right, and e2 shows it. Of the 1.2 us too few 1.05 are `l_sum`, which I took from a trace in which POOL was idle beside it; e4 gives them back (4.7). The old trace had a sign of it: `l_norm` took 2.07 us there beside POOL's mask [rows 8], and takes 1.62 alone in e1.
- **Stalls 4 and 5**, `x_exp10` and 12, and `t_xnT`: 2.2 and 3.3 forecast, 1.7 (0.47 and 1.25 in the step at 1307.8) and 2.6 measured. The first is right within half a microsecond, the second 0.7 too high.
- **Stall 6**, `h_carry`: 1.5 forecast, 0.2 measured. The five small scans are there, but PE comes late. In its place stand waits that I had not listed: `x_c2s` 1.4, the gates' transposes 1.1, `f_route` 0.4, `t_y0` at the jump 0.45. The first three follow DVE's and ACT's work in the second half of the step, which I had taken to be covered as before; the last is the fetch of PE's instructions, of which the change makes more.
- **The clock**, 1 us a batch forecast, 7.2 measured. Rival C (0.13) was the mechanism, with 6.5 of extra price. I had held one spell of the old trace against many short stalls and called it rare. In 25 steady batches of the changed kernel all 50 idle stretches of PE over 4 us were followed by the lower level, 15 of 27 between 2.5 and 3, 23 of 76 between 1 and 2, and none of 39 between 0.7 and 1; what the old kernel had per step was the last kind and shorter. The length of one stretch does not settle it: of those between 1 and 2 us 19 of 25 at the gates' transposes were followed by the lower level, close behind the two waits at `x_c2s`, and none of 16 at `c_us0`. With stalls of 4.6 and 3.3 us in my own list, C was not a rival but part of the forecast: it had to be added to every long stall.
- The sum with what was measured, over the same sixteen steady batches: 70.0 before, - 2.2 + 18.8 + 7.2 = 93.8, against 93.85. The three parts share out the whole batch by the way they are counted, so this sum is no test of the causes; the experiments are.
- **Rival A**, PE stays the bound, was wrong for this order of the program. With another order the time does come below the kernel before: e11 reaches 2356 us, inside A's 2232 to 2395, though 124 us above A's own sum. **B** fell: no stall was half its size but one. **D** fell, as the pair's 0.072 shows.
- The range was too narrow, because its upper end added C's price to stalls that I took for known. Both could go wrong in the same direction, and did: a longer idle is also a slower clock.

## What to carry to other kernels

Walk every queue that an instruction's inputs come through, DMA issue included, and ask of each operation in front of a late one whether it could stand behind it: moving two names in one list was worth 380 of 695 us here. Count a stall of PE twice if it is of several microseconds (all of those over 4 us here), once for the idleness and once for the slower clock behind it. Judge such a change by the engine's work at full clock and by the waits apart: the new recurrence was 29% slower in one order and 2.2% faster in another.

## What the hardware showed that I had not expected

- Useless products in a wait made the program faster, by 116 us with 9.5 us of added work a batch (e9), because the clock stayed up.
- An operation of DVE that begins while POOL's is running takes most of the rest of POOL's on top: `l_sum` on two SBUF inputs 2169 ns instead of 1224 (e4), the first instruction of `l_norm` on one input 1.36 us instead of 0.40 (e1).
- A jump of the loop cost PE 4.6 to 5.1 us when the 2 MB load of the gates was under way at that moment (e8), and mostly 0.7 to 1.2 in the changed kernel. At each of 60 jumps PE went on 1.5 to 1.9 us after a 16 KiB block of its instructions had landed. The kernel before, with 10819 instead of 14243 matmul records, has no such wait.
- A wait that is put to issue can be an ordinary one: 42 of 42 at `c_int0` in e8 and e10 ended 0.10 us after the POOL operation that PE needed.
